# v's projection three slots behind k's, and the bonus as the last of a pair's five activations

**Profiler page.** How to read it: one execution, slowest core, us unless ns; L and a number is a source line. 1 busy time by engine, 2 the same in 40 slices (tenths; PEclk the granted TensorE clock), 3 DMA queues, 4 the chain that set the end, 5 groups by cost and what they waited for, 6 DMA issues and landing times. The chain is left out here.

```text
span 1832.8 us, 26498 instructions
## 1 busy us (share of the span) xinstructions
PE 1531.4 (84%) x9898; PEld 1007.8 (55%) x9898; DVE 1511.9 (82%) x2085; ACT 997.1 (54%) x1221; POOL 38.1 (2%) x36
## 2 busy tenths in 40 slices
PE   3999988899788988989888997999889898877145
PEld 3966774477545665457644775456744676432011
DVE  4634688987989888988889879897889779897996
ACT  2222454665466654755546654665547565457565
POOL 2200000000000000000000000000000000000000
PEclk9999999999999999999999999999999999986566
DMA  4213111212022020221212120220212120100001
GB/s 113 77 37 96 28 44 42 65 52 79 9 63 78 19 70 25 70 66 29 55 38 74 47 75 9 65 75 18 70 36 59 30 56 15 33 16 2 17 0 35
DMA packets 41075, 86.51 MB, mean 47 GB/s; under 512 B 11856, under 2 KB 18800, under 8 KB 38640
## 3 DMA queue, kind: packets, MB, share of 16 engines
q1 hardware_dynamic: 40944, 84.77, 17.1%
HBM read 36.22 MB, written 12.58 MB: 27 GB/s over the span
## 5 line engine op out<-in xcount | busy, mean ns | idle before, releaser
L665 PE MATMUL banks<-wq_a,x_a 128*128 128x192 f16 (+1 forms) x2376 | 424.9, 250 | 31.8 <-DMA x_c<-low 13.8
L665 PE MATMUL banks<-wq_b,x_b 128*128 128x192 f16 (+1 forms) x2376 | 424.7, 250 | 0.0
L923 ACT ACTIVATE qkT<-banks,pix_mask 128x192 f32<-128x192 f32 (+1 forms) x264 | 108.6, 415 | 396.8 <-PE banks L665 384.2
L665 PEld LDWEIGHTS banks<-wq_a,x_a 128*128 128x128 f16 (+1 forms) x2376 | 239.0, 101 | 64.0 <-issue 53.9
L665 PEld LDWEIGHTS banks<-wq_b,x_b 128*128 128x128 f16 (+1 forms) x2376 | 237.4, 100 | 31.1 <-issue 30.5
L1384 DVE TENSOR_TENSOR_SCAN q_run<-ax,q_run,bx 96x512 f32<-96x512 f32 x120 | 147.3, 1268 | 92.0 <-ACT ax L1033 88.7
L665 PE MATMUL banks<-v_a,a_a 128*96 128x512 f16 x576 | 223.0, 387 | 0.3 <-DMA a_c<-a_a 0.2
L665 PE MATMUL banks<-v_b,a_b 128*96 128x512 f16 x576 | 222.0, 385 | 0.0
L1423 DVE TENSOR_TENSOR_SCAN o_run<-cols,o_run,kv 96x512 f32<-96x512 f32 x128 | 157.2, 1268 | 2.3
L657 PE MATMUL banks<-xs,kvr_scaled 96*96 96x512 f32 x256 | 130.6, 638 | 33.1 <-ACT kv L913 32.5
L665 PE MATMUL banks<-x_a,wq_a 128*96 128x512 f16 x360 | 146.3, 406 | 7.3 <-DVE low L1304 7.3
(11 more groups left out here) (193 smaller groups left out, 2625.4 us busy)
## 6 DMA issues: line engine op xcount, KB each, us to landing
xst<-x SPq DMA_DIRECT2D x56, 384.0 KB, 3.7
xs<-x SPq DMA_DIRECT2D x15, 768.0 KB, 6.7
x_b<-x_a SPq DMA_DIRECT2D x32, 195.0 KB, 2.5
x_c<-low SPq DMA_DIRECT2D x96, 65.0 KB, 2.1
out<-xs SPq DMA_DIRECT2D x8, 768.0 KB, 4.3
out<-xs SPq DMA_DIRECT2D x14, 384.0 KB, 4.0
v_b<-v_a SPq DMA_DIRECT2D x16, 195.0 KB, 2.5
v_c<-low SPq DMA_DIRECT2D x48, 65.0 KB, 2.0
```

The costliest lines, as they stand in the source:

```text
L665: mm = pe.matmul(dst, stationary, moving, start=(i == 0), stop=(i == n - 1))
L923: act.activation(qkT[0:m, i % QRING, :], QBANK[RING_BANK["q", i]][0:m, 0:QK], ACT.Copy, scale=pix_mask[0:m, i:i + 1]).then_inc(qk_evac, 1)
```

**Timings so far.**

- time, median of 3: 1835.61 us (1832.76 to 1835.84)
- the profiled execution: 1834.73 us, span 1832.8 us
- TensorE matmuls busy: 1531.4 us, 84%
- VectorE busy: 1511.9 us, 82%
- ScalarE busy: 997.1 us, 54%
- GpSimd busy: 38.1 us, 2%
- mean granted TensorE clock: 0.928 of full speed

**Task.**

```
def wkv_scan(w, u, k, v):
    def step(carry, kv_t):
        p, q, o = carry
        no = maximum(o, u + kt);  A = exp(o - no);  Bw = exp(u + kt - no)
        y = (A * p + Bw * vt) / (A * q + Bw)
        no2 = maximum(w + o, kt);  A2 = exp(w + o - no2);  B2 = exp(kt - no2)
        return ((A2 * p + B2 * vt, A2 * q + B2, no2), y)
...
k, v, r = xs @ Wk.T, xs @ Wv.T, xs @ Wr.T
x_bi = 0.5 * (wkv_scan(w, u, k, v) + flip(wkv_scan(w, u, flip(k), flip(v))))
h = layernorm(sigmoid(r) * x_bi);  out = h @ Wo.T
x = x + conv_attention(_gn(x))
x = x + recurrence(_gn(x))
```

**Patch.** v's projection of a pair goes to the pair's first slot, from two slots ahead of it; its evacuation follows one slot later, as before. k's stays three slots ahead. In the steps beside an attention, ScalarE's exponential for the bonus moves from third to fifth of a pair's five activations, as it already is in the last image.

```diff
@@ kv_slot
     if times is ALONE:
         return max(GN2["bias"], times["pairs"][n // 4] - 4)
-    return times["pairs"][n // 4] - 3 + n % 4 // 2
+    return times["pairs"][n // 4] + KV_AT[n % 4 // 2]
...
+KV_AT = [-3, 0]
@@ shared_banks
         if j < HALF:
-            uses += [(p - 3 + w, 0, ("kv", 2 * j + w)) for w in range(2)]
+            uses += [(p + KV_AT[w], 0, ("kv", 2 * j + w)) for w in range(2)]
         else:
             uses += [(p + BESIDE["var"], 1, ("var", j)), (p + BESIDE["r"], 3, ("r", j))]
@@ ScalarE, recurrence
                     act.activation(b_t, dk[:], ACT.Relu, bias=rw, scale=-1.0)
                     act.activation(a_t, dk[:], ACT.Relu, bias=decay).then_inc(excess, 1)
-                    if times is not ALONE:
-                        act.activation(e_t, dk[:], ACT.Exp, bias=uc).then_inc(bonus_ready, 1)
                     act.wait_ge(excess, unit(b, j) + 1)
                     act.activation(b_t, b_t, ACT.Exp, scale=-1.0)
                     act.activation(a_t, a_t, ACT.Exp, scale=-1.0).then_inc(exps, 1)
-                    if times is ALONE:
-                        act.activation(e_t, dk[:], ACT.Exp, bias=uc).then_inc(bonus_ready, 1)
+                    act.activation(e_t, dk[:], ACT.Exp, bias=uc).then_inc(bonus_ready, 1)
```

**Forecast.** The prediction took TensorE and VectorE as both close to full, the time moving mostly with TensorE's idle gaps, then VectorE's lateness. Sum: 1835.6 - 22 (v's move) - 2 (bonus) = 1812 us, range 1797 to 1831.

**After the run.** Change in run time: -1.1%.

The changed kernel takes 1814.28 us (1811.05 to 1817.33) against 1834.21 us for the kernel before in the same runs: ratio 0.9891, 95% interval 0.9869 to 0.9913, 20 us faster. The profiled execution took 1817.33 us, its span is 1815.4 us, and the mean granted TensorE clock in it was 0.919. It is the slowest of four: the others took 1812.89, 1811.05 and 1815.67 us at 0.927, 0.928 and 0.918, so differences of some 5 us between two profiles mean little.

A forecast was written before the change was run, and what follows sets the result against it.

The forecast's parts named there:

- 22 us of gain from v's move: At k's, v's and r's products: TensorE's evacuation waits go, net 3.2 us an image over seven images, 22 us.
- 2 us from the bonus: ScalarE's bonus behind the two exponentials the scans wait for: VectorE waits less, counted as 2 us in all.
- VectorE's saving: Ahead of the scans: about 1.1 us of each of VectorE's waits goes, 5 us an image.
- as TensorE waits little for VectorE: Reason given for counting VectorE's 5 us an image as only 2 us in all.
- TensorE's new wait for the sigmoid: At the first pair's v product, slot 9: a 1.2 us gap plus 1.28 us table load, 2.4 us an image.
- a way to the other side: v's evacuation delays the scans in most pairs and the sigmoid's gap runs to 6 us: about 1846 us; slower 0.08.

**Why the predicted time was right and its sum was wrong.**

The forecast was 1812 us, with 22 us of gain from v's move and 2 us from the bonus. The measured 1814.3 us lies by it, 20 us of gain by the ratio, but the two terms were nearly the wrong way round: beside each other the bonus gave 13.6 us and v's move 6.4. One term was 16 us too large and the other 12 us too small; that they cancel is luck.

**The bonus is the main cause.** With the bonus made last and v left in place the kernel took 1822.22 us against 1836.04, ratio 0.9926 (0.9911 to 0.9940): 13.6 of the 20 us. Taken the other way round it is worth more: from v moved alone (ratio 1.0028) to both (0.9891) it is 25 us. ScalarE makes the bonus in 1.13 us, and it no longer stands ahead of the two exponentials that a pair's scans read. With the bonus alone, VectorE's waits ahead of the scans fell from 88.7 to 57.8 us, TensorE's waits for VectorE from 210.5 to 199.5 us, and its busy time by 4.0 us at a mean clock of 0.929 to 0.931 against 0.921 to 0.927. The prediction had the mechanism and the size of VectorE's saving (5 us an image forecast; 30.9 us over the seven images that run beside an attention are 4.4). The step that failed was to weigh it at 2 us "as TensorE waits little for VectorE". From 600 to 1200 us of the kernel before, TensorE waited 43.7 us for VectorE and 19.0 for ScalarE, and I had looked only at those waits that end at k's, v's and r's products.

**v's move doesn't gain by itself.** With v moved in all pairs and the bonus in its old place the kernel took 1841.51 us against 1836.04, ratio 1.0028 (1.0011 to 1.0046), where 22 us of gain were forecast. The gaps went as forecast: TensorE's waits for ScalarE fell from 67.7 to 45.0 us, 22.7 us. The step that failed was that they would come off the time. TensorE's waits for VectorE grew by 15.3 us and its busy time by 12.6 us. VectorE had not become faster: its waits for the projection of the layer norm's output, 34.8 us before, fell to 2.1 and those ahead of the scans rose from 88.7 to 123.2, so the sum of the two went from 123.5 to 125.3 us. With the bonus last the same two add up to 94.4 us without v's move and 94.0 us with it: the bonus takes some 30 us off these waits, v's move in all pairs takes nothing off. Its parts differ: with v moved in the second to fourth pair alone the two come to 115.8 us, in the first alone to 133.7.

**The two are worth more together in three of the four pairs.** v moved in the second to fourth pair alone gave 3 us (0.9983); together with the bonus the kernel took 1809.62 us, ratio 0.9851 (0.9833 to 0.9868), where 0.9926 and 0.9983 make 0.991: 13.8 us beside the bonus, where it gave 3 without it. About 21 us of TensorE's waits for ScalarE go in both cases. Without the bonus 15.1 us come back as waits for VectorE and 5.1 us as busy time; with it 8.2 us come back and busy time falls by 2.0. My reading is that a gap of TensorE is hidden as long as VectorE is the one behind, and comes through to a larger part once VectorE gets its weights earlier. The ratios show that the two moves are worth more together; that VectorE's lateness is what hides the gap is argued from sums of single profiles, in which some 5 us may be chance, and VectorE's load was not changed by itself.

**The first pair loses, and what it loses is clock.** The prediction took TensorE's new wait for the sigmoid as 1.2 and 1.28 us, which make 2.5 and not its 2.4, in seven images; it is 2.60 us, in six. What it left out, a term put at nothing, is what follows the gap: the granted clock was half behind five of the six. With v moved in the first pair alone the kernel took 1848.66 us, ratio 1.0072 (1.0055 to 1.0088), 13 us slower. The same matmuls were busy 21.0 us longer (a few us less against a usual execution of the kernel before), at a mean clock of 0.916 to 0.918 against 0.923 to 0.927, although TensorE's waits for both engines together were 7.3 us less. On top of the other parts of the change the first pair costs about 7 us (0.9851 without it, 0.9891 with it), and there too it is busy time, 14.8 us more, with 4.8 us less of waits. The first pair's scans are also late: in the changed kernel VectorE stood 5.48 us ahead of them around 830 us, 1.85 us in the kernel before. Whether that costs anything beside the clock was not measured apart.

The prediction had named a way to the other side, 1846 us: v's evacuation delays the scans in most pairs, and the sigmoid's gap runs to 6 us. The longer gap alone makes 25 of the 34 us; for the delay it gave no sum. The gap didn't grow, and the delay seen in the first pair came from the order on TensorE: behind v's evacuation ScalarE still waited 0.66 us for TensorE. Whether the evacuation's own place costs anything in the other pairs stays open: put behind the activations it held the banks against the next pair's k, and the kernel took 1869.95 us, ratio 1.0192.

**Taking the sigmoid's gap away gives back clock and no waits.** With the first pair's v one slot later still, behind the finished sigmoid, the changed kernel went from ratio 0.9891 to 0.9850, 7.5 us. Of the waits for the sigmoid 12.5 us are gone, but 7.5 us of waits for the evacuation of q and k came instead and 4.3 us for VectorE, so the waits for both engines together are 251.3 and 250.8 us. The span is 9.1 us shorter, and 8.9 us of that is busy time. This rests on one profile of each kernel, and two of the changed kernel's four executions had the higher clock (0.927 and 0.928) with the gap in place, so the size is less sure than the direction.

The sum, by ratios on 1835 us: bonus 13.6 us, v in the second to fourth pair beside it 13.8 us, v in the first pair minus 7.3 us: 20 us. In another order the parts have other sizes, as above.

**What to carry to other kernels.**

When two engines are both near 88% busy, a wait removed on one may count for little while the other is behind: here 22.7 us of waits gone gave no time. Look at all that each engine waits for, over the whole span, before giving a gap its full price. Of several results that one engine makes in a row, make the one last whose reader is itself behind readers of the others; here it gave 13.6 us by itself and took no work away. When a use of a shared bank moves, write down the new neighbour on each side: the old gap of 1.17 us became one of 2.60 us, because the new neighbour has a table load in it, and the clock fell behind it.

**What the runs showed of the hardware.**

**The clock fell to half behind five of six gaps of 2.60 us, and behind none of six of 1.17 us.** Stretches of 5 us at the six sigmoid gaps of the changed kernel, and below them at six 1.17 us gaps ahead of r's product in the kernel before (the column behind POOL is the granted clock):

```profile
400.00:405.00 5.00, 4.89 (x23) 3.50 (x24) 5.00 (x10) 1.34 (x2) 0.00 (x0) 0.68 0.01 2
609.00:614.00 5.00, 4.51 (x17) 2.31 (x18) 5.00 (x9) 1.72 (x2) 0.00 (x0) 0.66 0.00 0
821.00:826.00 5.00, 4.57 (x18) 2.15 (x19) 5.00 (x9) 1.66 (x2) 0.00 (x0) 0.66 0.00 2
1030.00:1035.00 5.00, 4.15 (x33) 3.02 (x34) 5.00 (x8) 2.50 (x4) 0.00 (x0) 1.00 0.00 0
1240.00:1245.00 5.00, 5.00 (x24) 3.40 (x25) 5.00 (x9) 1.14 (x1) 0.00 (x0) 0.66 0.00 0
1450.00:1455.00 5.00, 4.67 (x12) 2.20 (x13) 5.00 (x9) 1.56 (x2) 0.00 (x0) 0.50 0.00 0
```

```profile
401.00:406.00 5.00, 4.38 (x36) 3.25 (x37) 4.96 (x8) 1.20 (x3) 0.00 (x0) 1.00 0.00 0
615.00:620.00 5.00, 4.72 (x40) 3.59 (x41) 4.96 (x9) 1.20 (x3) 0.00 (x0) 1.00 0.00 0
829.00:834.00 5.00, 4.27 (x34) 3.14 (x35) 4.90 (x8) 1.20 (x3) 0.00 (x0) 1.00 0.00 0
1041.00:1046.00 5.00, 4.82 (x41) 3.69 (x42) 4.96 (x9) 1.20 (x3) 0.00 (x0) 1.00 0.00 0
1253.00:1258.00 5.00, 5.00 (x44) 3.87 (x45) 4.96 (x9) 1.29 (x2) 0.00 (x0) 1.00 0.00 0
1464.00:1469.00 5.00, 4.86 (x41) 3.73 (x42) 4.96 (x9) 1.20 (x3) 0.00 (x0) 1.00 0.00 0
```

Behind five of the six long gaps part of the stretch ran at half clock, 1.2 GHz instead of 2.4, and the four matmuls took up to 3.73 us, where they took 1.96 behind each of the six short gaps. With v moved in the first pair alone there were six gaps of 2.59 us, and the four matmuls behind them took 2.28 to 3.73 us. The Trainium skill, TensorE: Matmul & The Clock Gate, section Part 1: The HAM clock gate, says that a gate halves the array's clock, from 2.4 to 1.2 GHz, when the array has been idle of late; the trace agrees, with these two levels behind the long gaps.

**Over whole runs the clock follows these gaps only in part.** The executions of the four kernels with the sigmoid's gap were granted 0.900 to 0.928 on the mean, those of the five without it 0.919 to 0.931. The changed kernel alone was granted 0.918 to 0.928 in four executions, with 1811.05 us at the highest clock and 1815.67 and 1817.33 at the two lowest. Why one kernel's executions differ so was not looked into.

**A table load cost its 1.28 us and no more.** In the changed kernel the activation before the load ends at 818.96 us, the load starts at 818.98 and the sigmoid at 820.27. The 32 loads of this kind, 1283 ns each, have 0.6 us of idle ahead of them in all. The Trainium skill, ScalarE: Activation LUTs, section What ACT_TABLE_LOAD costs, gives 1283 ns for the load, which agrees, and about 1380 ns of drain beside it for each switch; no such time stands ahead of the load or of the sigmoid in this trace, and the measurement decides here.
